# Keys and queries kept as rows and multiplied by the head projection in four row groups of the array

## The chip, the cores and the metric

One Trainium2 chip, one core of it. The metric is device time in microseconds (us) of one execution. The kernel before took 303.51 us (median of 3 runs, 302.3 to 303.71). The engines are named as in the profile: PE is the TensorE matmul, PEld its weight load, DVE the VectorE, ACT the ScalarE, POOL the GpSimd, SP the SyncE that issues most transfers.

## The reference

A layer with linear attention and a mixture of experts, on x of 8 sequences x 512 tokens x 128 features, all float32.

```python
qkv = x @ w_qkv                                   # 128 -> 3 * 128
q_proj = elu1(einsum('bhnd,hdf->bhnf', q, proj))  # 16 heads, 8 -> 32 features each
k_proj = elu1(einsum('bhnd,hdf->bhnf', k, proj))  # elu1(x) = x + 1 if x > 0 else exp(x)
kv = einsum('bhnf,bhnd->bhfd', k_proj, v)
z = 1 / (einsum('bhnf,bhf->bhn', q_proj, k_proj.sum(2)) + 1e-8)
attn = einsum('bhnf,bhfd->bhnd', q_proj, kv) * z
x = layernorm(x + attn @ w_out + b_out)
# experts: cosine scores against 8 expert vectors, the best two, softmax of the two
h = gelu(x @ W1[e] + b1[e]);  y = h @ W2[e] + b2[e]     # 128 -> 512 -> 128
x = layernorm(x + sum of the two chosen y, weighted)
```

## The kernel before

Tokens lie on partitions in four tiles of 128 per sequence (T = 4); features of all heads are 512 columns in four chunks of 128 (FC = 4), each chunk of four heads, whose 32 key or query components lie on 32 partitions. Each engine has its own instruction list, written out by hand, and they meet by semaphores alone; nothing reorders the lists.

**Prologue** (sequence 0). PE transposes the key and query halves of the weight (L662) and multiplies them by the block-diagonal projection (L668), which gives two folded 128x512 weights. ACT (L858, L860) and DVE (L1163, L1167) split each into a rounded high part and a low rest.

**Attention loop**, s = 1 to 7. Iteration s does the keys and queries of sequence s, the rest of the attention of r = s - 1, and the gate of q = s - 2; the POOL list is one further behind and scatters rows of o = s - 3.
- transpose_x (L525) and take_x (L804) give xT, the sequence with features on partitions. ACT (L806) and DVE (x_low, L941) split it too into high and low.
- keys and queries (L535, L546) call three (L516): high by high, high by low, low by high, each a 128x512 matmul in the one-pass type. keys gives features as columns of 128 tokens, queries gives 128 features as rows by 512 tokens; 24 such matmuls a sequence. Results fill the four PSUM banks of the two pairs. Half a sequence of keys is handed to ACT as soon as its pair of banks is full: exps (L808) does Exp (L812) and Relu (L813) on 1024 columns, and features (L952, DVE) makes min(exp, 1) + relu of them.
- sums (L565) multiplies key features by values and by ones, in four column groups of the array; mask_sums, transpose_sums and take_sums bring that into the form of two weights.
- denominators (L593), numerators (L580, four column groups), invert (L966, L968 on DVE), expand (L602), normalize_heads (L974), mix_x and mix_heads (L612, L619), row_statistics (L979 to L986), root_ln1 (a power on POOL, L379) and norm_rows (L990) give x2, the first layer norm.
- transpose_x2, gate (L640), square_norms (L843), guard_norms (L995), root_norm (a power on POOL, L383) and top_two (L1000 to L1027) choose the experts; the last of these makes member and its running sums. rank (L648, L650), place (L1040 to L1051) give each token and choice a row in a table sorted by expert.
- POOL then scatters x2 to these rows with indirect DMAs (L398), one per 128 tokens and choice: 8 a sequence, 64 in all. In iteration s, its list is: 4 first choices of o, root_norm(q), 2 second choices, root_ln1(r), 2 second choices. A second choice's first row waits until the first choices have landed, then an iota (L413) rewrites the row number.

**Expert tail.** 71 tiles (NT) of 128 sorted rows. SP loads tile i nine ahead (LOOK). PE transposes it (L723), does up (L731) and down (L748); DVE copies the transposed tile (L1237) and the expert's weight (L1249) and adds the bias (take_y, L1258) into one of YR = 12 buffers; ACT does the Gelu (L896); POOL scatters the result (L421). The first 25 tiles (N1) need only the rows of sequences 0 to 3; tile 25 and later wait in SP's list until all 64 scatters have landed (L297, L298). The rest of sequences 6 and 7 is woven in between the first tiles (PE_TAIL, ACT_TAIL, DVE_TAIL), on POOL in an order written out at L488 to L506: 24 row scatters and y 0 to 7 come before the plain run of y scatters. From tile 47 on, sequences are blended and normalised (C_AT), each after load_y has read the y rows back.

## Time and profile before

| | |
|---|---|
| median of the runs | 303.51 us |
| the profiled execution's own time | 303.1 us |
| its span on the core | 301.2 us |
| PE busy | 281.7 us, 94% |
| PEld busy | 253.1 us, 84% |
| DVE busy | 203.9 us, 68% |
| ACT busy | 192.2 us, 64% |
| POOL busy | 178.6 us, 59% |
| row scatter, issue to landing (median) | 2.4 us |
| load of a tile, issue to landing (median) | 1.9 us |

The span runs from the first to the last instruction; some 1.9 us lie around it. Busy is the time in which an engine had at least one instruction under way. A matmul of float32 appears as two records (its high and its low half). In rows of a timeline the first number is the start, the second the length until the last of the merged instructions ended; consecutive groups overlap, because a matmul's end is some 0.16 us behind the start of the next. The attention loop ends at about 132 us, the tail's plain tile loop at about 284 us.

### The profile page before, as it was taken

Reading aid. Unit: us, or ns where it says so; the run is one execution under the profiler, and the core shown is the slowest. Engines: PE = TensorE matmul, PEld = TensorE weight load, DVE = VectorE, ACT = ScalarE, POOL = GpSimd, SP = SyncE. Lnnn points to the kernel's source line nnn. Section 1 sums busy time; section 2 is a strip of 40 time slices with the busy share of each in tenths; the row PEclk is TensorE's granted clock in tenths of the full one; section 3 lists DMA queues with packets and bytes.
Section 4 is the critical chain, followed back from the end, with each engine's and each line's share of the span. In section 5 each row is a group of like instructions: output and inputs, shape, how many; then the busy total and the mean of one; then the engine's idle time right before and its main releaser. Section 6 shows DMA issues by size and latency. Waiting matters only on the chain.

```text
span 301.2 us, 9189 instructions
## 1 busy us (share of the span) xinstructions
PE 281.7 (94%) x2738; PEld 253.1 (84%) x2738; DVE 203.9 (68%) x786; ACT 192.2 (64%) x518; POOL 178.6 (59%) x204
## 2 busy tenths in 40 slices
PE   5999999999999999959999899999999999999970
PEld 3787878787878878748899889999999999999960
DVE  1586749596768988685766675544444688988851
ACT  4588496867776767836367446666556665778742
POOL 2500121677786776786766777777765547666741
PEclk9999999999999999997999999999999999999996
DMA  5990001011111010334311232444424534451341
GB/s 145 347 298 29 36 3 37 27 64 48 55 46 36 29 39 30 81 86 106 93 37 37 64 103 85 114 109 109 115 66 124 163 113 141 143 177 57 121 138 58
DMA packets 23556, 27.93 MB, mean 93 GB/s; under 512 B 4250, under 2 KB 16584, under 8 KB 23510
## 3 DMA queue, kind: packets, MB, share of 16 engines
q1 hardware_dynamic: 19190, 18.82, 21.7%
q0 software_dynamic: 4320, 8.53, 8.5%
q8 instruction: 24, 0.39, 0.5%
q14 instruction: 22, 0.18, 0.2%
HBM read 16.17 MB, written 11.62 MB: 92 GB/s over the span
## 4 chain that ended last, share of the span: by engine, by line
PE 63%; DVE 15%; POOL 8%; issue 7%; DMA 3%; DVEq 1%; ACT 1%; SPq 1%; ACTq 0%; POOLq 0%
PE pair L731 19%; PE pair L748 10%; PE bank L748 9%; POOL routed_rows L398 5%; DVE k_feat L952 3%; PE pair L517 3%; PE bank L565 3%; PE pair L518 2%; PE pair L519 2%; PE pair L723 2%; PE bank L593 2%; PE bank L640 2%; PE bank L531 2%; PE bank L580 1%; DVE q_feat L952 1%
## 5 line engine op out<-in xcount | busy, mean ns | idle before, releaser
L896 ACT ACTIVATE h<-pair,w_t 128x128 f32<-128x128 f32 x284 | 81.2, 369 | 53.3 <-PE pair L731 53.1
L421 POOL DMA_INDIRECT expert_rows<-y_sb,xt x71 | 72.0, 1015 | 35.9 <-DVE y_sb L1258 20.4
L398 POOL DMA_INDIRECT routed_rows<-x,slot_of x64 | 68.9, 1077 | 27.1 <-issue 21.1
L731 PE MATMUL pair<-xtT,w_t 128*128 128x128 f32 x568 | 76.0, 277 | 1.3 <-DVE w_t L1249 1.1
L731 PEld LDWEIGHTS pair<-xtT,w_t 128*128 128x128 f32 x568 | 69.0, 192 | 2.7 <-DVE w_t L1249 2.4
L1249 DVE COPY w_t<-w_sb 128x516 f32 x71 | 31.2, 440 | 23.4 <-issue 22.1
L748 PE MATMUL pair<-w_sb,h 128*128 x288 | 38.2, 276 | 0.4 <-ACT h L896 0.4
L748 PE MATMUL bank<-w_sb,h 128*128 x280 | 37.5, 277 | 0.0
L812 ACT ACTIVATE expo<-pair 128x1024 f32<-128x1024 f32 x32 | 33.0, 1031 | 4.8 <-DVE k_feat L952 2.4
L748 PEld LDWEIGHTS pair<-w_sb,h 128*128 128x128 f32 x288 | 35.0, 192 | 0.6 <-issue 0.6
L748 PEld LDWEIGHTS bank<-w_sb,h 128*128 128x128 f32 x280 | 34.0, 192 | 0.2
L813 ACT ACTIVATE relu<-pair 128x1024 f32<-128x1024 f32 x32 | 33.3, 1040 | 0.0
L379 POOL TENSOR_TENSOR rs<-ve,minus_half 128x4 f32<-128x4 f32 x8 | 11.2, 1400 | 32.2 <-DVE ve L986 32.2
L952 DVE SCALAR_TENSOR_TENSOR k_feat<-expo,relu 128x1024 f32<-128x1024 f32 x16 | 19.5, 1219 | 2.1 <-ACT relu L813 2.1
L1237 DVE COPY xtT<-pair 128x128 f32<-128x128 f32 x71 | 19.9, 281 | 0.8 <-PE pair L723 0.6
L723 PE MATMUL pair<-ident,xt 128*128 128x128 f32 x71 | 19.5, 274 | 0.6 <-DVE xtT L1237 0.6
L952 DVE SCALAR_TENSOR_TENSOR q_feat<-expo,relu 128x1024 f32<-128x1024 f32 x16 | 19.6, 1223 | 0.0
L1258 DVE TENSOR_TENSOR y_sb<-bank,w_sb 128x128 f32<-128x128 f32 x35 | 10.1, 288 | 10.9 <-PE bank L748 10.8
L1258 DVE TENSOR_TENSOR y_sb<-pair,w_sb 128x128 f32<-128x128 f32 x36 | 10.4, 288 | 10.3 <-PE pair L748 10.2
L905 ACT ACTIVATE z<-z,nm,rs 128x128 f32<-128x128 f32 x30 | 12.9, 497 | 6.3 <-DVE nm L1295 4.2
L383 POOL TENSOR_TENSOR inv_norm<-norm_c,minus_half 128x4 f32<-128x4 f32 x8 | 9.9, 1234 | 8.2 <-DVE norm_c L995 8.2
L517 PE MATMUL pair<-xT_hi,wq_hi 128*128 128x512 f32 x32 | 14.0, 437 | 0.1
(219 smaller groups left out, 507.8 us busy)
## 6 DMA issues: line engine op xcount, KB each, us to landing
xt<-routed_rows SPq DMA_DIRECT2D x71, 66.0 KB, 1.9
yb<-expert_rows SPq DMA_DIRECT2D x7, 512.0 KB, 3.4
x_tok<-in_L_attn_x_dram SPq DMA_DIRECT2D x8, 256.0 KB, 2.9
w_sb<-in_L_ffn_W_dram SPq DMA_DIRECT2D x1, 2048.0 KB, 9.5
out_dram<-z SPq DMA_DIRECT2D x7, 256.0 KB, 2.1
expert_rows<-y_sb,xt POOLq DMA_INDIRECT x71, 2.3
routed_rows<-x,slot_of POOLq DMA_INDIRECT x64, 2.4
routed_rows<-pad_rows SPq DMA_DIRECT2D x8, 66.0 KB
```

The lines of the kernel that those rows point to most:

```text
L398: pool.indirect_dma_start(out=xs_dram, out_offset=bass.IndirectOffsetOnAxis(ap=slot_of[:, s, t, k:k + 1], axis=0), in_=x2[:, s * T + t, :] ...
L421: pool.indirect_dma_start(out=y_dram, out_offset=bass.IndirectOffsetOnAxis(ap=xt_u[:, i % XR, D:D + 1], axis=0), in_=y_sb[:, i % YR, :], i ...
L517: nc.tensor.matmul(dst, w_hi, m_hi, start=start, stop=False)
L723: nc.tensor.transpose(B[2][:, 0:P], xt[:, i % XR, 0:D], ident[:, :]).then_inc(s_tT, 1)
L731: mm = nc.tensor.matmul(B[i % 2][:, cols(c)], w1_t[:, i % WR, cols(c)], xtT[:, i % 2, :], start=True, stop=True)
L748: mm = nc.tensor.matmul(B[3 + i % 2][:, 0:D], h[:, i % 2, cols(c)], rows[:, bass.ds(offset, D)], start=(c == 0), stop=(c == CH - 1))
L812: nc.scalar.activation(expo[:, i % 2, :], src, ACT.Exp)
L813: nc.scalar.activation(relu[:, i % 2, :], src, ACT.Relu).then_inc(s_relu, 1)
L896: ins = nc.scalar.activation(h[:, i % 2, cols(c)], B[i % 2][:, cols(c)], ACT.Gelu, bias=w1_t[:, i % WR, F + c:F + c + 1])
L952: nc.vector.scalar_tensor_tensor(out=dst.rearrange("p j n -> p (j n)"), in0=expo[:, i % 2, :], scalar=1.0, in1=relu[:, i % 2, :], op0=ALU. ...
L1249: nc.vector.tensor_copy(w1_t[:, i % WR, :], w1_flat[:, bass.ds(shift[i], CW)]).then_inc(s_w1_t, 1)
L1258: nc.vector.tensor_tensor(y_sb[:, i % YR, :], B[3 + i % 2][:, 0:D], flat[:, bass.ds(shift[i], D)], ALU.add)\
```

## The change

- The folded weights and all high and low splits go. key_rows and query_rows multiply the sequence by the key and query weights in full float32, one 128x512 matmul each, into banks 0 and 1 of the feature banks; ACT copies the results to kT and qT (take_keys, take_queries).
- keys multiplies kT by the projection: 16 matmuls, each with 32 rows of kT (one head chunk) by 128 tokens as stationary operand and that chunk's 32x128 projection block as moving operand; the four chunks use four row groups of the array and four banks. queries is 4 matmuls, projection block stationary, 512 tokens of qT moving, one row group and bank each. Key features now lie by chunk instead of by token tile.
- keys waits for the previous sequence's last exps and both copies and signals once; queries waits for both key exps and signals once.
- The lists of PE, ACT and DVE are reordered; values(s + 1) moves ahead of sums(s), top_two and normalize_heads ahead of features(s, 0), place and weigh forward, features(s, 2) behind mask_sums and norm_rows.
- The running sums of member (two DVE operations) become three more matmuls in rank.
- POOL's row scatters are numbered 0 to 63 and cut by ROWS_AT: 7 an iteration for four iterations, 8 in the last, 36 in the loop and 28 behind it (before 40 and 24). All rows of an iteration come ahead of root_ln1.
- x(0) is loaded ahead of the weights; YR goes from 12 to 16, Y_EARLY from 8 to 7.
- PE's tile 0 additionally waits until the last exps have read the banks that it writes.

```diff
-    YR = 12
+    YR = 16
...
-    Y_EARLY = 8
+    Y_EARLY = 7
+    ROWS_AT = (((0, 4), (4, 7)), ((7, 12), (12, 14)), ((14, 18), (18, 21)), ((21, 25), (25, 28)), ((28, 32), (32, 36)))
...
-        k_feat = sb("k_feat", [P, T, NF])
+        k_feat = sb("k_feat", [P, FC, N])
...
+        def group(c):
+            return slice(c * G, (c + 1) * G)
+        def feature_bank(c):
+            return pair[1 - c // 2][:, c % 2, :]
+        def head_block(c):
+            return proj_bd[group(c), c * HC:(c + 1) * HC, :].rearrange("p h f -> p (h f)")
...
+            load_x(0)
             sp.dma_start(wqkv_raw[:, :], w_qkv).then_inc(s_in_qkv, 16)
             sp.dma_start(proj_raw[:, :], proj_matrix.rearrange("h i f -> (h i) f")).then_inc(s_in_qkv, 16)
-            load_x(0)
...
             for s in range(SEQS):
                 r, q, o = s - 1, s - 2, s - 3
                 if o >= 0:
-                    first_choice(o, range(T))
+                    scatter_rows(*ROWS_AT[o][0])
                 if q >= 0:
                     root_norm(q)
                 if o >= 0:
-                    second_choice(o, range(0, 2))
+                    scatter_rows(*ROWS_AT[o][1])
                 if r >= 0:
                     root_ln1(r)
-                if o >= 0:
-                    second_choice(o, range(2, T))
-            first_choice(SEQS - 3, range(T))
+            scatter_rows(36, 40)
             root_norm(SEQS - 2)
-            second_choice(SEQS - 3, range(T))
+            scatter_rows(40, 44)
             scatter_y(0)
             root_ln1(SEQS - 1)
-            for i in range(1, 4):
+            scatter_rows(44, 48)
+            scatter_y(1)
+            scatter_rows(48, 52)
+            root_norm(SEQS - 1)
+            for i in range(2, 4):
                 scatter_y(i)
-            first_choice(SEQS - 2, range(T))
-            root_norm(SEQS - 1)
+            scatter_rows(52, 56)
             scatter_y(4)
-            second_choice(SEQS - 2, range(T))
-            scatter_y(5)
-            first_choice(SEQS - 1, range(T))
-            for i in range(6, 8):
+            scatter_rows(56, 60)
+            for i in range(5, 7):
                 scatter_y(i)
-            second_choice(SEQS - 1, range(T))
+            scatter_rows(60, 64)
...
+            def key_rows(s):
+                pe.wait_ge(s_xT_sb, s + 1)
+                if s == 0:
+                    pe.wait_ge(s_in_qkv, 32)
+                wait_if(pe, s_relu, 4 * s - 1)
+                nc.tensor.matmul(feature_bank(0), wqkv_raw[:, D:2 * D], xT[:, s % 2, :], start=True, stop=True)\
+                    .then_inc(s_kp, 1)
+            def query_rows(s):
+                pe.wait_ge(s_xT_sb, s + 1)
+                wait_if(pe, s_relu, 4 * s - 1)
+                nc.tensor.matmul(feature_bank(1), wqkv_raw[:, 0:D], xT[:, s % 2, :], start=True, stop=True)\
+                    .then_inc(s_qp, 1)
+            def keys(s):
+                pe.wait_ge(s_kT, s + 1)
+                pe.wait_ge(s_qT, s + 1)
+                wait_if(pe, s_relu, 4 * s)
+                if s == 0:
+                    pe.wait_ge(s_proj_bd, 1)
+                for t in range(T):
+                    for c in range(FC):
+                        mm = nc.tensor.matmul(feature_bank(c)[:, cols(t)], kT[group(c), cols(t)], head_block(c),
+                                              start=True, stop=True)
+                mm.then_inc(s_pre, 1)
+            def queries(s):
+                pe.wait_ge(s_relu, 4 * s + 2)
+                for c in range(FC):
+                    mm = nc.tensor.matmul(feature_bank(c), head_block(c), qT[group(c), :], start=True, stop=True)
+                mm.then_inc(s_pre, 1)
...
-                            mm = nc.tensor.matmul(B[5][c * G:(c + 1) * G, w * P:(w + 1) * P], rows, k_feat[:, t, cols(c)],
+                            mm = nc.tensor.matmul(B[5][c * G:(c + 1) * G, w * P:(w + 1) * P], rows, k_feat[:, c, cols(t)],
...
             def rank(s):
-                pe.wait_ge(s_member, 3 * s + 3)
+                pe.wait_ge(s_member, s + 1)
                 pe.wait_ge(s_dest, 14)
                 W = (T + 1) * E
-                nc.tensor.matmul(rank_bank(s)[:, 0:W], tri[:, :], member[:, 1:T + 2, :].rearrange("p t e -> p (t e)"),
+                nc.tensor.matmul(rank_bank(s)[:, 0:W], tri[:, :], member[:, T:2 * T + 1, :].rearrange("p t e -> p (t e)"),
                                  start=True, stop=False)
-                nc.tensor.matmul(rank_bank(s)[:, 0:W], ones_b[:, :],
-                                 member[:, T + 2:2 * T + 3, :].rearrange("p t e -> p (t e)"),
-                                 start=False, stop=True).then_inc(s_rank, 1)
+                for k in range(1, T + 1):
+                    mm = nc.tensor.matmul(rank_bank(s)[:, 0:W], ones_b[:, :],
+                                          member[:, T - k:2 * T + 1 - k, :].rearrange("p t e -> p (t e)"),
+                                          start=False, stop=(k == T))
+                mm.then_inc(s_rank, 1)
...
-            pe.wait_ge(s_in_qkv, 32)
-            for i in range(2):
-                mm = nc.tensor.transpose(B[6][:, cols(i)], wqkv_raw[:, cols(i)], ident[:, :])
-            mm.then_inc(s_wqkT_ps, 1)
             transpose_x(0)
-            pe.wait_ge(s_wqkT, 1)
-            pe.wait_ge(s_proj_bd, 1)
-            for i in (1, 0):
-                nc.tensor.matmul(B[7 if i else 5], wqkT[:, i, :], proj_bd[:, :, :].rearrange("p h f -> p (h f)"),
-                                 start=True, stop=True).then_inc(s_fold, 1)
+            keep_warm(6, B[0])
+            key_rows(0)
+            query_rows(0)
             values(0)
-            keep_warm(6, B[0])
-            pe.wait_ge(s_fold_lo, 1)
-            for i in range(2):
-                for j in range(2):
-                    keys(0, i, j)
+            keep_warm(2, B[0])
+            keys(0)
             pe.wait_ge(s_in_gate, 64)
             pe.wait_ge(s_sim, 5)
             nc.tensor.transpose(B[6][:, 0:P], wp_raw[:, :], ident[:, :])
             nc.tensor.matmul(B[6][:, P:P + E], sim_n[:, :], ident[0:E, 0:E], start=True, stop=True)
             nc.tensor.matmul(B[6][:, P + E:P + E + E * CH], b1_rows[:, :], ident[0:E * CH, 0:E * CH],
                              start=True, stop=True).then_inc(s_cols_ps, 1)
-            pe.wait_ge(s_fold_lo, 2)
-            for j in range(2):
-                queries(0, 0, j)
             pe.wait_ge(s_v_tok, 1)
             transpose_x(1)
-            for j in range(2):
-                queries(0, 1, j)
             pe.wait_ge(s_cols, 1)
             nc.tensor.matmul(B[7][:, 0:E], wp_raw[:, :], simT[:, :], start=True, stop=True).then_inc(s_gfold, 1)
+            keep_warm(8, B[5])
+            queries(0)
+            values(1)
             sums(0)
             for s in range(1, SEQS):
                 r, q = s - 1, s - 2
-                values(s)
-                for j in range(2):
-                    keys(s, 0, j)
+                key_rows(s)
                 transpose_sums(r)
                 if q >= 0:
                     transpose_x2(q)
-                for j in range(2):
-                    keys(s, 1, j)
+                query_rows(s)
                 if q >= 0:
                     gate(q)
+                keys(s)
                 denominators(r)
                 numerators(r)
-                for j in range(2):
-                    queries(s, 0, j)
                 expand(r)
                 mix_x(r)
-                for j in range(2):
-                    queries(s, 1, j)
-                mix_heads(r)
                 if s + 1 < SEQS:
                     transpose_x(s + 1)
+                queries(s)
+                mix_heads(r)
                 if q >= 0:
                     rank(q)
+                if s + 1 < SEQS:
+                    values(s + 1)
                 sums(s)
...
-                wait_if(act, s_pre, 4 * (s - 1))
+                wait_if(act, s_mix_x, s - 1)
                 nc.scalar.activation(xT[:, s % 2, :], B[4], ACT.Copy).then_inc(s_xT_sb, 1)
-                act.wait_ge(s_xT_sb, s + 1)
-                nc.scalar.activation(xT_hi[:, s % 2, :], xT[:, s % 2, :], ACT.Copy).then_inc(s_xT_hi, 1)
+            def take_keys(s):
+                act.wait_ge(s_kp, s + 1)
+                wait_if(act, s_pre, 2 * s - 1)
+                nc.scalar.activation(kT[:, :], feature_bank(0), ACT.Copy).then_inc(s_kT, 1)
+            def take_queries(s):
+                act.wait_ge(s_qp, s + 1)
+                wait_if(act, s_pre, 2 * s)
+                nc.scalar.activation(qT[:, :], feature_bank(1), ACT.Copy).then_inc(s_qT, 1)
             def exps(s, i):
-                act.wait_ge(s_pre, 4 * s + i + 1)
+                act.wait_ge(s_pre, 2 * s + i // 2 + 1)
                 wait_if(act, s_feat, 4 * s + i - 1)
                 src = pair[1 - i % 2][:, :, :].rearrange("p j n -> p (j n)")
...
             for s in range(1, SEQS):
                 r, q = s - 1, s - 2
                 take_values(s)
+                take_keys(s)
+                take_sums(r)
                 if q >= 0:
                     take_x2(q)
-                take_sums(r)
-                exps(s, 0)
+                take_queries(s)
                 if q >= 0:
                     square_norms(q)
+                exps(s, 0)
                 take_numerators(r)
                 exps(s, 1)
-                exps(s, 2)
                 if q >= 0:
                     gap_to_tanh(q)
                 if s + 1 < SEQS:
                     take_x(s + 1)
+                exps(s, 2)
                 exps(s, 3)
...
-                nc.vector.tensor_tensor(member[:, 1:T + 1, :], chosen[:, :, 0, :], chosen[:, :, 1, :], ALU.add)\
+                nc.vector.tensor_tensor(member[:, T:2 * T, :], chosen[:, :, 0, :], chosen[:, :, 1, :], ALU.add)\
                     .then_inc(s_member, 1)
-                dve.wait_ge(s_member, 3 * s + 1)
-                nc.vector.tensor_tensor(member[:, T + 3:2 * T + 3, :], member[:, 0:T, :], member[:, 1:T + 1, :], ALU.add)\
-                    .then_inc(s_member, 1)
-                dve.wait_ge(s_member, 3 * s + 2)
-                nc.vector.tensor_tensor(member[:, T + 5:2 * T + 3, :], member[:, T + 3:T + 5, :],
-                                        member[:, T + 5:2 * T + 3, :], ALU.add).then_inc(s_member, 1)
...
             for s in range(1, SEQS):
                 r, q = s - 1, s - 2
+                if q >= 0:
+                    guard_norms(q)
                 invert(r)
                 if q >= 0:
-                    guard_norms(q)
+                    top_two(q)
+                normalize_heads(r)
                 features(s, 0)
-                normalize_heads(r)
-                if q >= 0:
-                    top_two(q)
                 features(s, 1)
                 row_statistics(r)
-                if s + 1 < SEQS:
-                    x_low(s + 1)
-                features(s, 2)
+                if q >= 0:
+                    place(q)
                 mask_sums(s)
                 norm_rows(r)
                 if q >= 0:
-                    place(q)
+                    weigh(q)
+                features(s, 2)
                 features(s, 3)
-                if q >= 0:
-                    weigh(q)
                 if q == EARLY - 1:
                     first_list()
```

## Rows read from the trace of the kernel before

**Rows 1.** Stretches: length, busy (xcount) of PE, PEld, DVE, ACT, POOL; clock, DMA, GB/s

```profile
97.20:113.20 16.00, 15.93 (x181) 13.20 (x181) 14.71 (x64) 11.70 (x25) 11.07 (x11) 1.00 0.11 35
185.00:260.00 75.00, 75.00 (x671) 74.85 (x671) 45.92 (x169) 46.82 (x164) 50.17 (x50) 1.00 0.39 113
```

**Rows 2.** Timeline of PE over one period: start, us, what

```profile
97.21 1.08 PE L565 MATMUL bank<-k_feat,v_tok 128*32 128x128 f32 x32
...
100.01 0.48 PE L517 MATMUL pair<-wk_hi,xT_hi 128*128 128x512 f32 x1
...
101.49 0.38 PE L572 MATMUL bank<-ident,kv_m 128*128 128x128 f32 x2
...
104.57 1.08 PE L593 MATMUL bank<-q_feat,ks_w 128*32 128x128 f32 x32
105.47 1.04 PE L580 MATMUL bank<-q_feat,kv_w 128*32 128x512 f32 x8
106.44 0.50 PE L517 MATMUL pair<-xT_hi,wq_hi 128*128 128x512 f32 x1
...
113.21 1.06 PE L565 MATMUL bank<-k_feat,v_tok 128*32 128x128 f32 x29
```

**Rows 3.** Timeline of POOL, same period

```profile
98.67 1.42 POOL L379 TENSOR_TENSOR rs<-ve,minus_half 128x4 f32<-128x4 f32 x1 [2.09 <-DVE ve L986]
...
106.97 0.97 POOL L398 DMA_INDIRECT routed_rows<-x,slot_of  x1 [0.30 <-issue]
107.96 1.49 POOL L383 TENSOR_TENSOR inv_norm<-norm_c,minus_half 128x4 f32<-128x4 f32 x1
...
114.66 1.42 POOL L379 TENSOR_TENSOR rs<-ve,minus_half 128x4 f32<-128x4 f32 x1 [1.99 <-DVE ve L986]
```

**Rows 4.** Timeline of DVE, same period

```profile
103.33 0.16 DVE L1056 TENSOR_TENSOR nf_a<-pos,e_cap 128x8 f32<-128x8 f32 x1
...
106.13 0.28 DVE L966 TENSOR_SCALAR den<-bank 128x128 f32<-128x128 f32 x1
...
109.68 0.25 DVE L1000 TENSOR_TENSOR scores<-bank,inv_norm 128x16 f32<-128x16 f32 x2
...
111.93 1.22 DVE L952 SCALAR_TENSOR_TENSOR k_feat<-expo,relu 128x1024 f32<-128x1024 f32 x1
113.07 0.89 DVE L979 BATCH_NORM_STATS2 st<-bank 128x6 f32<-128x128 f32 x4
```

**Rows 5.** PE and PEld under way at once, in 0.02 us of L593

```profile
104.60:104.62 0.02, 0.02 (x5) 0.02 (x8) 0.02 (x1) 0.02 (x1) 0.02 (x1) 1.00 0.00 0
```

**Rows 6.** Groups of instructions: count, busy us, mean ns, idle before

```profile
L731 PE MATMUL pair<-xtT,w_t 128*128 128x128 f32 x568 | 76.0, 277 | 1.3 <-DVE w_t L1249 1.1
L731 PEld LDWEIGHTS pair<-xtT,w_t 128*128 128x128 f32 x568 | 69.0, 192 | 2.7 <-DVE w_t L1249 2.4
L806 ACT ACTIVATE xT_hi<-xT 128x512 fp32r<-128x512 f32 x8 | 5.0, 631 | 0.3
L831 ACT ACTIVATE num<-bank 128x512 f32<-128x512 f32 x8 | 4.8, 600 | 4.3 <-PE bank L580 4.3
```

**Rows 7.** Timeline of ACT: last relu of sequence 0 and of sequence 7

```profile
20.11 1.02 ACT L813 ACTIVATE relu<-pair 128x1024 f32<-128x1024 f32 x1
...
130.57 1.02 ACT L813 ACTIVATE relu<-pair 128x1024 f32<-128x1024 f32 x1
```

**Rows 8.** Stretches at the hand-over to the tail

```profile
132.50:135.00 2.50, 1.20 (x7) 0.73 (x7) 1.85 (x7) 0.87 (x3) 1.99 (x3) 1.00 0.31 84
135.00:137.00 2.00, 1.86 (x8) 1.74 (x8) 1.48 (x5) 0.08 (x1) 1.50 (x2) 0.58 0.43 101
```

**Rows 9.** Timeline, tail: last row scatter; first blend on DVE

```profile
183.62 0.97 POOL L398 DMA_INDIRECT routed_rows<-x,slot_of  x1 [0.30 <-issue]
...
236.62 0.35 DVE L1269 SCALAR_TENSOR_TENSOR z<-yb,probs,x 128x128 f32<-128x128 f32 x1
```

**Rows 10.** Timeline of PE in the prologue

```profile
5.71 3.52 PE L668 MATMUL bank<-proj_bd,wqkT 128*128 128x512 f32 x4
```

92 lines of the change are left out of this document (29 added, 63 removed).

## Prediction

> **What bounds the kernel now.** I read the stretches first. In the tail PE is busy 75.00 of 75.00 us; in a period of the attention loop it is busy 15.93 of 16.00, while ACT has 11.70, DVE 14.71 (with 3 us of a list that only one period has) and POOL 11.07 [rows 1]. So PE is full in both stages, and the change touches the loop. The timeline of PE says what fills the 16.00 us between two starts of sums (97.21 and 113.21): a burst of six 128x512 matmuls takes 1.48 us (100.01 to 101.49), and there are four bursts, two of keys and two of queries: 5.91 us of the period [rows 2].
>
> PE is not alone. The timelines of POOL and DVE show a ring of the same length [rows 3, 4]: root_ln1 98.67 to 100.09; six row scatters to 107.96, 1.31 us each; root_norm to 109.45; top_two from 109.68 to 111.93; one features, 1.14; row statistics from 113.07, after which the next root_ln1 starts at 114.66. That adds up to 16.0 with no hole in it. POOL's 2.0 us of waiting before root_ln1 is no slack: it waits for DVE, which waited for POOL. A gain on PE alone would therefore be lost to this ring; what the change does to both has to be priced.
>
> **PE, per period.** Removed: 5.91. Added:
> - key_rows and query_rows, full float32, 128x512. Not in the loop today. Lower end: L580, four matmuls of that size in four column groups, 105.47 to 106.44 = 0.97 for the bundle and, without the hand-over, about 0.87 [rows 2]; one alone streams the same columns. Upper end: two of them in the prologue took 5.71 to 9.07, 1.68 each [rows 10], at a time when all PE records are twice as long as later. In the loop PE is never idle, so I take 0.87: 1.74 together.
> - keys, 16 matmuls 128x128 in four row groups. No row of before has row groups. Nearest: L593, 16 matmuls in four column groups, 104.57 to 105.47 = 0.90 [rows 2]. Upper end: no overlap. A full-array float32 matmul of 128 columns costs 0.22: L731 is 76.0 us busy in 71 bursts of four, 1.07 each, of which the last 0.18 lies under the next group, as L593's does (1.08 long, 0.90 to the next start) [rows 2, 6]. 16 x 0.22 = 3.5. I take 0.90.
> - queries, 4 matmuls 128x512: 0.95 by L580, 3.5 without overlap. I take 0.95.
> - rank, three more 40-column matmuls: 0 to 0.3, I take 0.15.
>
> Sum: 16.00 - 5.91 + 1.74 + 0.90 + 0.95 + 0.15 = 13.83.
>
> Why the lower ends: in 0.02 us of L593 eight weight loads and five matmuls are under way at once [rows 5]. The array works on several groups at a time for loads as well as products, and these row groups write four different banks. What is not shown is that row groups do as column groups do.
>
> The Trainium skill speaks on both sides. TensorEngine Tiling (Array Packing), section Key Properties, says that tiles load and multiply independently of each other; TensorE: Matmul & The Clock Gate, section Measured speedup vs the span model, gives four row tiles with 512 columns 3.07 times instead of four, by which an estimate for queries is 4 x 0.87 / 3.07 = 1.13 instead of 0.95, 0.2 us more a period.
>
> **PE's waits.** I walk the new list from the end of queries(s - 1), steps that stay with their length in the same timeline (sums 1.9, denominators 0.9, numerators 0.95 [rows 2, 4], and a tile's four 128-column matmuls 0.9 as above): mix_heads 0.9, rank 0.4, values 0.9, sums 1.9: 4.1. key_rows 5.0, transposes 5.7, query_rows 6.6, gate 7.6 (the copy of qT is ready at 7.3, hidden), keys 8.5, denominators 9.4, numerators 10.4. expand then waits for den and reciprocal, 9.6 + 1.3 = 10.95: 0.55 of waiting. expand 11.95, mix_x 13.2, transpose_x 13.6. exps(s, 1) starts after the numerators' copy at 11.1 and ends at 12.95, in time. queries ends at 14.55. With 0.1 for hand-overs a period is 14.65.
>
> ACT: -0.55 (the high copy), + 2 x 0.55 (kT, qT; L831 and L806 are such copies, 600 and 631 ns, of which 0.5 to 0.55 until the next starts) [rows 6]. 12.3 busy. Its idle time covers this, but it is thinner: exps(s, 0) starts only with keys complete (8.6) and exps(s, 2) with queries complete, then 3.7 until exps(s, 3) is done; sums of 4.1 covers that.
>
> DVE: x_low -0.6, member -0.4; free except in its order, next.
>
> **The ring, per period.** root_ln1 1.42, four rows instead of six 5.25, root_norm 1.4, top_two 2.25 - 0.4 = 1.85, and now normalize_heads 0.6 and both features 2.3 in it, statistics 1.6, hand-overs 0.2: 14.6. Two rows leave (-2.6), two DVE operations enter (+1.75), two leave (-0.4). The rows behind root_norm (3, at most 4: 5.2) fit into the 6.4 us of DVE work. So both rings come out at 14.6 to 14.65. Special periods: s = 4 has five rows ahead of root_norm, +1.3; s = 5's list (103.33 to 106.13, 2.8 us) [rows 4] now stands in front of guard_norms and invert of s = 6, of which 1.1 is not covered; s = 7 begins with an iota and its wait, +1.0.
>
> **The loop.** Before: last relu of sequence 0 starts at 20.11, of sequence 7 at 130.57, 110.5 for seven periods [rows 7]. After: s = 1 has no gate (1.0), no x2 transposes (0.4), no rank (0.4) and no POOL work: 13.8 - 1.8 + 0.4 of waits = 12.4. Six at 14.65 = 87.9 and 3.4 for the special ones: 103.7, rounded up to 104.0 for steps that I walked without jitter. Gain 6.5 us.
>
> **Prologue.** x lands about 0.9 earlier (SP issues it first), the fold goes (3.4 us of PE) [rows 10], but key_rows and query_rows are as long as the fold at that clock, and queries(0) stands behind the eight warming matmuls and both key exps. My walk has the last relu of sequence 0 at 20.2 against 20.11. I take 0; bounds 1 us slower, 2 faster.
>
> **Hand-over.** Today gate runs at a granted clock of 0.58, between the two levels of 2.4 and 1.2 GHz, after a stretch of 2.5 us of which PE stood still for 1.3 [rows 8], partly because six rows and an iota on POOL had delayed root_ln1. With all of iteration 7's rows ahead of it and no values(8), denominators can start 4.4 after the last relu instead of 5.6: gain 1.2; the clock may well fall again, so I take nothing for it.
>
> **Tail.** Per tile nothing changes. But POOL has 28 rows and 7 y's (35 x 1.31 = 46) to do instead of 24 and 8 (42). Walking its list from root_ln1(6), the last row starts at 179.4, against 183.62 [rows 9]: only 4 us earlier while PE is 7.7 earlier. A tile takes 1.9 (75.00 us for 671 matmul records, 17 a tile) [rows 1]; the first blend is at tile 47, so PE wants tile 25 at 236.6 - 1 - 22 x 1.9 = 193.8 now and 186 then. Landing (2.4) and load (1.9) put it at 184 to 185 with SP's issues. root_norm(7) also comes 1 us late for top_two(7). I take +0.5; bounds 0 to 3. YR = 16 covers the larger backlog: y 7 lands at about 182, and its buffer is wanted again by y 23 at 187. load_y(0) lands some 8 us before 236.6 [rows 9], so in time.
>
> **Sum.** 6.5 + 0 + 1.2 - 0.5 = 7.2. The profiled execution took 303.1 (span 301.2 and 1.9 around it), the median of the runs is 303.5, so the two may be used alike. 303.1 - 7.2 = 295.9.
>
> **Rival 1, slower: the row groups take their weights in turn.** The stationary operand of keys is 128 columns wide, where L593's was 32. If a load of 128 columns holds the load path whatever its rows, keys needs 32 loads (high and low of 16), and by L731 two loads go with each 0.22 us matmul, 0.11 each: 3.5 us, 2.6 more than taken; queries has 8 loads, 0.9, mostly under its products, but the in-order start of its halves can cost 0.4. All of it is on the PE ring, in front of exps(s, 0). A period is 17.65, seven give +21, and 295.9 + 20 = 316; with no overlap at all (+5.1 a period) 331. For it: weight loads of L731 are under way nearly as long as its products (69.0 against 76.0) [rows 6], and no row shows a 32-row load. Against: rows 5. It decides from 1.0 us a period on, that is keys longer than 1.9 us.
>
> The skill's TensorE: Matmul & The Clock Gate, section LDWEIGHTS, says "A 32×128 weight load takes the same time as a 128×128 weight load"; if such loads do not overlap either, that is this rival.
>
> **Rival 2, a small gain or none: the ring holds.** The POOL-DVE ring has every step that it needs and two more of DVE's in it. If a row costs 1.5 instead of 1.31, or if tile 25 comes 3 us late, 4 to 6 us of the 7.2 go: 299 to 302. For it: the ring is as full as PE now. Against: -2.6 of rows is a count.
>
> **Rival 3, faster than forecast.** PE's 13.83 reached in full, prologue 2 us better: 303.1 - 110.5 + 96 + 1 - 3 = 287 to 291. Against: both rings have to lose their waits.
>
> **Chances.** Forecast, 291 to 299: 0.60. Rival 2: 0.16, of which 0.11 still faster by over 0.5% (1.5 us, about what can be told from no change) and 0.05 within. Rival 3: 0.05. Rival 1: 0.19, slower throughout. Faster 0.76, same 0.05, slower 0.19. The range leaves out the fastest corner and most of rival 1, whose lower end (keys about 2.2 us) gives 304: 290 to 304. The forecast's own range is 291 to 299.
>
> **What would show it.** keys and queries at 0.9 to 1.1 us each, as bundles in PE's timeline (3.5 is rival 1); key_rows at 0.87; starts of sums 14.4 to 15.0 apart; expand waiting about 0.5 for DVE; root_ln1 to root_ln1 as long as PE's period, with four rows ahead of root_norm; s = 4, 6, 7 longer by about 1; the last relu at 124; the last row scatter at 179 and a pause of PE at most 1 us at tile 25. I am wrong if periods stay near 16, or if PE stands still in the tail for more than 2 us.

## The result, and the profile after

The changed kernel took 299.84 us (median of 6 runs, 298.94 to 301.5); the kernel before, run beside it, 302.88 (6 runs, 302.3 to 303.71). The ratio is 0.9899, with an interval of 0.9873 to 0.9925. The forecast was 295.9: the sign was right, and the gain is 3.0 us instead of 7.2, less than half. The profiled span fell from 301.2 to 298.0, so the trace shows 3.2 us of gain. Reading its landmarks against the same ones of before splits it:

| from | to | before | after | gain |
|---|---|---|---|---|
| start | last relu of sequence 0 | 20.11 | 21.95 | -1.84 |
| there | last relu of sequence 7 | 110.46 | 106.06 | 4.40 |
| there | last start of down | 153.02 | 149.99 | 3.03 |
| there | end of the span | 17.6 | 20.0 | -2.4 |

Both relus stand in ACT's timeline, and the last down of both kernels further below. The two relus of after:

```profile
21.95 1.09 ACT L829 ACTIVATE relu<-pair 128x1024 f32<-128x1024 f32 x1
...
128.01 1.04 ACT L829 ACTIVATE relu<-pair 128x1024 f32<-128x1024 f32 x1
```

Top of the page of after: busy us and share per engine, and the granted clock in 40 slices of 7.45 us.

```profile
span 298.0 us, 9585 instructions
PE 273.0 (92%) x2926; PEld 235.7 (79%) x2926; DVE 196.6 (66%) x760; ACT 195.3 (66%) x523; POOL 175.0 (59%) x204
PEclk9959999999999999999999999999999999999977
```

The third slice (14.9 to 22.4 us) has a granted clock of five tenths, and the last two have seven. The view of stretches, with the columns of [rows 1], shows one steady period (from key_rows to key_rows), the prologue, and the hand-over to the tail:

```profile
52.43:67.77 15.34, 14.80 (x208) 10.74 (x204) 11.56 (x43) 12.43 (x25) 9.86 (x11) 1.00 0.18 50
13.00:15.00 2.00, 0.55 (x3) 0.55 (x4) 1.97 (x7) 1.89 (x4) 0.00 (x0) 0.76 1.05 311
15.00:19.00 4.00, 4.00 (x18) 2.17 (x18) 1.94 (x6) 0.06 (x1) 0.00 (x0) 0.50 1.06 292
133.00:135.00 2.00, 2.00 (x28) 1.16 (x21) 1.46 (x4) 1.97 (x7) 1.39 (x3) 1.00 0.53 105
```

A period is 15.34 us, where it was 16.00 [rows 1] and 14.65 was forecast. (The period shown ahead of the prediction is one of the shorter ones: the starts of sums before are 15.99 to 16.01 us apart three times and 16.39 or 16.40 three times.) The hand-over no longer has the clock of 0.58 [rows 8]: it is 1.00, and gate takes 1.12 us there. In the prologue the clock has fallen to 0.50, the lower of its two levels (1.2 of 2.4 GHz), where no fall was priced.

PE's timeline over the same period, to be read as [rows 2], start to start:

```profile
52.43 1.12 PE L542 MATMUL pair<-xT,wqkv_raw 128*128 128x512 f32 x2
53.40 0.38 PE L587 MATMUL bank<-ident,kv_m 128*128 128x128 f32 x2
...
54.14 1.02 PE L548 MATMUL pair<-xT,wqkv_raw 128*128 128x512 f32 x2
55.00 1.18 PE L656 MATMUL bank<-gate_w,x2T 128*128 128x136 f32 x8
56.11 1.17 PE L559 MATMUL pair<-proj_bd,kT 32*128 32x128 f32 x32
57.22 1.08 PE L608 MATMUL bank<-q_feat,ks_w 128*32 128x128 f32 x32
...
59.70 1.16 PE L617 MATMUL bank<-inv_den,spread 128*128 128x128 f32 x8 [0.54 <-DVE inv_den L976]
...
62.63 1.14 PE L566 MATMUL pair<-qT,proj_bd 32*128 32x512 f32 x8
63.70 1.16 PE L635 MATMUL bank<-wo_c,attnT 128*128 128x128 f32 x8
64.69 0.18 PE L664 MATMUL bank<-member,tri 128*128 128x40 bf16 x1
```

key_rows (L542) takes 0.97, query_rows (L548) 0.86, keys (L559) 1.11, queries (L566) 1.07, and expand (L617) waits 0.54 for the reciprocal, as walked. Rival 1 is out: the row groups do overlap. A weight load of 32x128 for keys has a median of 187 ns in the trace, one of 128x128 in the tail of 192; 32 such loads would make 6.0 us in turn and lie in 1.11. The Trainium skill, TensorE: Matmul & The Clock Gate, section LDWEIGHTS, says that the loads of both shapes take the same time: 187 against 192 ns agrees, but the time of one load is not the time of a bundle.

The prologue on PE:

```profile
11.24 0.66 PE L527 MATMUL bank<-ident,x_tok 128*128 128x128 f32 x4
14.45 0.59 PE L694 MATMUL bank<-simT,wp_raw 128*128 128x8 f32 x2 [2.56 <-ACT simT L876]
14.90 1.95 PE L674 MATMUL bank<-ident 128*128 128x128 f32 x8
16.78 2.09 PE L566 MATMUL pair<-qT,proj_bd 32*128 32x512 f32 x8
18.80 2.08 PE L533 MATMUL bank<-wqkv_raw,xT 128*128 128x128 f32 x8
```

PE stands still for 2.56 us until ACT has copied simT, and that copy stands behind both exponentials of the keys. Then the eight warming transposes take 1.95 us, queries 2.09, values 2.08: twice their lengths elsewhere. Before, the bursts of keys kept PE at work until 13.41 us and those of queries from 14.29 to 17.57, and no pause between them was longer than 0.3.

And the end of the tail, PE's timeline:

```profile
278.00 1.15 PE L756 MATMUL pair<-w_sb,h 128*128 x8 [0.42 <-ACT h L910]
...
287.19 0.77 PE L793 MATMUL bank<-x,ident 128*128 128x128 f32 x2 [2.81 <-DMA yb<-expert_rows]
...
288.18 0.63 PE L795 MATMUL bank<-yb,diag 128*128 128x128 f32 x2
```

The same place of the kernel before:

```profile
283.59 1.15 PE L748 MATMUL pair<-w_sb,h 128*128 x8 [0.42 <-ACT h L896]
...
291.76 0.46 PE L785 MATMUL bank<-x,ident 128*128 128x128 f32 x2 [1.77 <-DMA yb<-expert_rows]
292.06 0.39 PE L786 MATMUL bank<-yb,diag 128*128 128x128 f32 x2
```

The last down starts 5.6 us earlier than before (278.00 against 283.59), yet the span ends only 3.2 earlier. The wait for the reloaded expert rows is 1.0 us longer, and the six groups of the blend then run at 0.63 instead of 0.39 each. This part was not in the forecast at all.

### The profile page after: what moved, and what is told of

Same layout as the page of the kernel before. It is cut to its first block, busy times and chain, and to the rows that moved or that the text cites. A ratio compares the mean times of both kernels' runs of the same rounds, so it can differ in the third digit from the quotient of the medians.

```text
span 298.0 us, 9585 instructions
## 1 busy us (share of the span) xinstructions
PE 273.0 (92%) x2926; PEld 235.7 (79%) x2926; DVE 196.6 (66%) x760; ACT 195.3 (66%) x523; POOL 175.0 (59%) x204
## 4 chain that ended last, share of the span: by engine, by line
PE 79%; DVE 9%; issue 3%; DMA 2%; ACT 2%; POOL 2%; DVEq 1%; SPq 0%; ACTq 0%; POOLq 0%
PE pair L739 20%; PE pair L756 10%; PE bank L756 9%; PE bank L580 4%; PE pair L566 3%; PE bank L617 3%; PE bank L627 3%; PE bank L533 3%; PE bank L635 3%; PE pair L542 3%; PE pair L559 3%; PE bank L608 2%; PE bank L656 2%; DVE inv_den L976 2%; PE pair L729 2%
## 5 line engine op out<-in xcount | busy, mean ns | idle before, releaser
L418 POOL DMA_INDIRECT routed_rows<-x,slot_of x64 | 70.3, 1098 | 23.3 <-issue 16.2
L1243 DVE COPY w_t<-w_sb 128x516 f32 x71 | 32.6, 460 | 22.4 <-issue 21.5
L388 POOL TENSOR_TENSOR rs<-ve,minus_half 128x4 f32<-128x4 f32 x8 | 8.4, 1051 | 40.2 <-DVE ve L994 40.2
L960 DVE SCALAR_TENSOR_TENSOR q_feat<-expo,relu 128x1024 f32<-128x1024 f32 x16 | 18.9, 1217 | 3.9 <-ACT relu L829 3.9
L960 DVE SCALAR_TENSOR_TENSOR k_feat<-expo,relu 128x1024 f32<-128x1024 f32 x16 | 18.9, 1217 | 1.9 <-ACT relu L829 1.9
L617 PEld LDWEIGHTS bank<-inv_den,spread 128*128 128x128 f32 x64 | 7.7, 191 | 10.7 <-DVE inv_den L976 10.7
L617 PE MATMUL bank<-inv_den,spread 128*128 128x128 f32 x64 | 9.2, 286 | 4.3 <-DVE inv_den L976 4.3
```

The source lines that it names most:

```text
L418: pool.indirect_dma_start(out=xs_dram, out_offset=bass.IndirectOffsetOnAxis(ap=slot_of[:, s, t, k:k + 1], axis=0), in_=x2[:, s * T + t, :] ...
L617: mm = nc.tensor.matmul(B[7][:, cols(t)], spread[:, t, :], inv_den[:, :], start=True, stop=True)
L960: nc.vector.scalar_tensor_tensor(out=dst.rearrange("p j n -> p (j n)"), in0=expo[:, i % 2, :], scalar=1.0, in1=relu[:, i % 2, :], op0=ALU. ...
L1243: nc.vector.tensor_copy(w1_t[:, i % WR, :], w1_flat[:, bass.ds(shift[i], CW)]).then_inc(s_w1_t, 1)
```

## The experiments

**The early warming: does the fallen clock make the late prologue?**

The edit puts 24 warming transposes ahead of the wait for simT and takes away the eight behind it.

```diff
+            keep_warm(24, B[5])
             pe.wait_ge(s_cols, 1)
             nc.tensor.matmul(B[7][:, 0:E], wp_raw[:, :], simT[:, :], ...).then_inc(s_gfold, 1)
-            keep_warm(8, B[5])
```

> The changed kernel with 24 warming transposes ahead of PE's wait for the copy of simT, and none behind it (changed kernel: 8 behind). In the changed kernel PE stands still for 2.6 us there, the granted clock is then 0.50 until about 20.8, and the eight transposes (1.88), queries(0) (2.02) and values(1) (2.0) run at twice their length, with ACT idle for 4.0 us in front of exps(0, 2). Theory (the fallen clock after the pause, and warming behind the pause instead of in it, made the prologue late): clock 1.00 throughout, queries(0) starts at about 14.9, last relu of sequence 0 at 18.3 to 18.9 instead of 21.95, and the whole kernel 3.0 to 3.6 us faster than the changed one, ratio to the kernel before about 0.979. Rival A (transposes do not hold the clock up): clock falls all the same, last relu at 20 to 20.5 because the eight left the path, gain about 1.5. Rival B (the prologue is hidden by something later, the gain is given back at tile 25 or at the hand-over): last relu early, but total within 1 us of the changed kernel.

Measured: 295.6 us (294.15 to 296.3, 5 runs), ratio 0.9743 (0.9717 to 0.9769). PE's timeline of the prologue, and then two stretches:

```profile
11.46 2.78 PE L674 MATMUL bank<-ident 128*128 128x128 f32 x24
...
14.41 1.14 PE L566 MATMUL pair<-qT,proj_bd 32*128 32x512 f32 x8
```

```profile
13.00:15.00 2.00, 2.00 (x22) 1.61 (x20) 1.97 (x7) 1.53 (x4) 0.00 (x0) 1.00 1.05 313
15.00:19.00 4.00, 4.00 (x82) 2.95 (x74) 2.99 (x8) 3.38 (x7) 0.00 (x0) 1.00 1.05 293
```

The clock stays at 1.00 through the same wait, queries takes 1.14 instead of 2.09, and the last relu of sequence 0 starts at 18.64 instead of 21.95; the loop ends 4.1 us earlier (123.95 against 128.01). The gain of 4.2 us is above the 3.0 to 3.6 expected: 3.3 of it lie in the prologue, 0.4 in the iteration s = 1 behind it. It is shown that the pause in the array and what stands behind it, not the new operations, cost the prologue. The edit does two things, and the next run takes them apart. With both, the prologue is 1.5 us faster than before (18.64 against 20.11).

**No warming at all there: are the eight transposes behind the pause of use?**

```diff
-            keep_warm(8, B[5])
```

> The changed kernel without the 8 warming transposes behind the wait for simT's copy. Theory (the clock has already fallen when they run, so they only cost their own 1.88 us and lift nothing in time): clock 0.50 from about 14.5 on as before, queries(0) 1.9 us earlier, but still 2.0 long; last relu of sequence 0 at about 20.0; total 1.5 to 1.9 us faster than the changed kernel, ratio about 0.984. Rival (they are what brings the clock back at 20.8, so without them sums(0) and the next iteration run at half clock too): gain under 0.5 us or a loss.

Measured: 301.57 us (299.6 to 301.94), ratio 0.9936 (0.9909 to 0.9963). queries(0) starts 1.85 us earlier and still takes 2.02 at a clock of 0.50; the last relu of sequence 0 starts at 20.11, that of sequence 7 at 126.84, 1.2 us earlier than after. So of the 3.3 us by which the early warming brought that first relu forward, 1.8 are the eight transposes at the fallen clock, and 1.5 are the clock itself. That part was as expected, and the whole time was not: expected were 1.5 to 1.9 us of gain, and the median is 1.7 above the one of after, with ratios whose intervals overlap. The profiled execution has a span of 297.8, since the part behind the last down is 20.4 us here (PE waits 3.24 us for the expert rows, and blends at the fallen clock). It is the fastest of the five, with a mean granted clock of 0.976; three of them took 301.57 to 301.94 us at 0.963 or 0.964, and where they lost the rest is not shown. So a gain of 1 us in the loop can be gone in the end part. That the eight transposes are in the wrong place is seen in the prologue, not in the time.

**The keys' matmuls in another order: is it the alternation of row groups that makes them overlap?**

```diff
-                for t in range(T):
-                    for c in range(FC):
+                for c in range(FC):
+                    for t in range(T):
```

> The changed kernel with keys' two loops exchanged: the four matmuls of one row group follow each other, then the next group's. The work is the same; matmuls of different row groups now stand four apart in the queue. Theory (the gain of row groups is overlap of neighbours in an in-order queue): keys takes 16 x 0.22 = 3.5 us, at most the ends of the groups overlap (2.7 to 3.5), in place of 1.11, each period 1.6 to 2.4 longer, total 11 to 17 us slower than the changed kernel, near 313. Rival (row groups run from a window of the queue, whatever the order): keys stays below 1.5 and the total within 3 us.

Measured: 314.07 us, one run, span 312.3. Timeline of PE:

```profile
60.92 2.82 PE L559 MATMUL pair<-proj_bd,kT 32*128 32x128 f32 x32
63.67 1.08 PE L608 MATMUL bank<-q_feat,ks_w 128*32 128x128 f32 x32
```

The same 16 matmuls take 2.75 us from start to start instead of 1.11 when neighbours share a row group. Each period is 1.65 us longer, and the kernel, by this one execution, slower than before. This is near to what Rival 1 would have looked like; whether the overlap is there depends on the order of two loops.

**Doubled queries, side by side and apart: how long is a bundle, and how long the hand-over?** In the first kernel the bundle is issued twice in a row:

```diff
-                for c in range(FC):
-                    mm = nc.tensor.matmul(feature_bank(c), head_block(c), qT[group(c), :], ...)
+                for _ in range(2 if s else 1):
+                    for c in range(FC):
+                        mm = nc.tensor.matmul(feature_bank(c), head_block(c), qT[group(c), :], ...)
```

> The four row-group matmuls of the queries' projection are issued twice, one bundle right behind the other, for s from 1 on (only the second is counted; the values are the same). Measures the bundle alone. Theory (hand-overs): between two groups of the same kind nothing is handed over, so a second bundle costs about what the forecast had, 0.87 to 0.95 us from start to start. Rival (the bundle itself is 1.07 long, wherever it stands): the second bundle costs 1.07. In either case the periods grow from 15.3 to about 16.3 us.

In the second the first copy stands ahead of mix_heads and the second behind it:

```diff
-                queries(s)
+                queries(s, False)
                 mix_heads(r)
+                queries(s)
```

> The same doubled bundle, but the first copy stands ahead of the four matmuls of mix_heads and the second behind them, so that the array changes between row groups and whole columns two times more. Theory (hand-overs of 0.1 to 0.2 us at each change): the added copy and its changes cost 1.15 to 1.3 us in the steps of PE. Rival (the bundle is 1.07 long wherever it stands, changes cost nothing): 1.07, as with the two side by side.

Each was run once (306.04 and 308.93 us), so only the lengths in the timelines are used. PE's timeline with the bundles side by side:

```profile
64.93 2.00 PE L567 MATMUL pair<-qT,proj_bd 32*128 32x512 f32 x16
66.86 1.16 PE L636 MATMUL bank<-wo_c,attnT 128*128 128x128 f32 x8
67.86 0.18 PE L665 MATMUL bank<-member,tri 128*128 128x40 bf16 x1
```

and with the bundles apart:

```profile
65.54 1.14 PE L566 MATMUL pair<-qT,proj_bd 32*128 32x512 f32 x8
66.61 1.16 PE L636 MATMUL bank<-wo_c,attnT 128*128 128x128 f32 x8
67.70 1.14 PE L566 MATMUL pair<-qT,proj_bd 32*128 32x512 f32 x8
68.78 0.19 PE L665 MATMUL bank<-member,tri 128*128 128x40 bf16 x1
```

Two bundles side by side take 1.93, so the second costs 1.93 - 1.07 = 0.86; with mix_heads the stretch is 2.93, against 2.06 in after. Apart, the stretch is 3.24: 1.18 more than after. The added 0.32 is the price of two more changes between row groups and whole rows. By the starts, some 0.21 of it lie behind a row-group bundle (1.07 against 0.86) and 0.1 ahead of the next (mix_heads 1.09 against 0.99). So the product time of four row groups was forecast well (0.86 against the 0.87 of one full matmul: the overlap is complete), and the hand-overs, for which the walk had 0.1 in all, were not. The Trainium skill, TensorE: Matmul & The Clock Gate, section Measured speedup vs the span model, gives four row tiles 3.07 times instead of four; by 4 x 0.87 / 1.07 these runs show 3.3 for a bundle alone among other work, and by 4 x 0.87 / 0.86 four times for one that follows its like; for this kernel the measured lengths decide.

**The old order of GpSimd under the new operations, and the new order under the old ones.** First the changed kernel with the row scatters and root_ln1, root_norm in the order of before (six rows in front of the norm; in the tail eight expert rows early and the row lists as they were).

```diff
                 if o >= 0:
-                    scatter_rows(*ROWS_AT[o][0])
+                    scatter_rows(8 * o, 8 * o + 4)
                 if q >= 0:
                     root_norm(q)
                 if o >= 0:
-                    scatter_rows(*ROWS_AT[o][1])
+                    scatter_rows(8 * o + 4, 8 * o + 6)
                 if r >= 0:
                     root_ln1(r)
+                if o >= 0:
+                    scatter_rows(8 * o + 6, 8 * o + 8)
...
```

> The changed kernel with POOL's list as in the kernel before: per iteration 4 rows, root_norm, 2 rows, root_ln1, 2 rows, so six rows between root_ln1 and root_norm, and the tail's list as before with 24 rows behind the loop and y 0 to 7. Theory (the ring over POOL and DVE would bind with six rows): ring = 1.04 + six rows 7.9 + root_norm 1.05 + top_two 1.85 + normalize_heads 0.6 + two features 2.3 + statistics 1.6 + 0.3 = 16.6 in s = 4 to 7 instead of 15.0 to 15.9, together 3 to 5 us more in the loop, partly given back in the tail because four rows fewer wait there; total 2 to 4 us slower than the changed kernel, about the time of the kernel before. Rival (PE alone binds, POOL has slack): within 1 us of the changed kernel.

Measured: 303.55 us (302.05 to 304.54, 10 runs), ratio 0.9997 (0.997 to 1.0024). What DVE waited for from 67.00 to 133.50 us (total, times, longest):

```profile
DVE scores L1009 <- POOL inv_norm L392: 8.5, 4, 2.3
```

and in after from 66.00 to 128.00:

```profile
DVE scores L1008 <- POOL inv_norm L392: 1.0, 1, 1.0
```

From key_rows to key_rows it is 15.35 us at s = 3 and 16.20, 16.38 and 16.37 from s = 4 on: the ring holds the loop, and with the old order of GpSimd the rest of the change is worth nothing. That rest holds the new lists of PE, ACT and DVE too, and by the sum of the ring in the prediction the list of DVE puts more work into the ring (normalize_heads and one more features) than it takes out. Whether the new operations would gain something with DVE's old list as well was not tested. Then the kernel before with the new lists alone:

```diff
-    YR = 12
-    Y_EARLY = 8
+    YR = 16
+    Y_EARLY = 7
+    ROWS_AT = (((0, 4), (4, 7)), ((7, 12), (12, 14)), ((14, 18), (18, 21)), ((21, 25), (25, 28)), ((28, 32), (32, 36)))
...
```

> The kernel before, folded weights and all, with GpSimd's part of the change alone: its rows in the new lists (16 expert-row buffers, 7 expert rows scattered early). Theory (both engines were full in the loop): TensorE holds the period at 16.0 us by itself, and nothing is gained: 302.5 to 304, ratio 0.997 to 1.003, periods of 16.0. Rival (the ring of GpSimd and VectorE alone set the 16.0 us, and the changed kernel gains by its queues): most of the change's 3 us come with this edit: 300 to 301, periods of 15.6 or less.

Measured: 305.28 us (304.71 to 306.28, 10 runs), ratio 1.0054 (1.0036 to 1.0073), slower than the 302.5 to 304 expected. The starts of sums are where they were, 15.97 to 16.74 us apart (before 15.99 to 16.40), so PE holds them by itself, and GpSimd's relief is worth nothing in the loop. The profile has the last relu of sequence 7 at 130.22 instead of 130.57 and still ends 1.5 us later. Its trace shows a place for that, PE's rank of sequence 7 in the tail, and a stretch behind it:

```profile
166.54 0.19 PE L648 MATMUL bank<-member,tri 128*128 128x40 bf16 x1 [1.25 <-DVE member L1027]
```

```profile
170.00:172.00 2.00, 2.00 (x12) 2.00 (x11) 0.58 (x2) 0.25 (x2) 1.40 (x2) 0.50 0.19 66
```

In the new list root_norm(7) stands behind more row scatters (it starts at 163.09, before at 161.48), DVE's scores wait 1.23 for it, and PE waits for member; before, PE had no wait there. Behind the wait the clock falls to 0.50, and two bursts of a tile take 1.7 and 1.6 us instead of 0.9. In after the same wait is 0.84 us, and the clock stays at 1.00. This is read from one trace, not tested by an edit. The two halves of the change are worth 0 and -1.6 us alone and 3.0 together.

**A shorter list for s = 4, with both warmings.** Two kernels: the early warming and 64 instead of 48 warming transposes ahead of the last blend; and the same with four rows instead of five in the list of s = 4.

```diff
-            keep_warm(2 * WARM, B[7])
+            keep_warm(2 * WARM + 16, B[7])
```

> 24 warming transposes ahead of the wait for the similarity columns instead of 8 behind it, and 64 warming transposes ahead of the last blend instead of 48. Theory: the changed kernel's end part is longer because the last blend waits 2.8 us on an idle array for the reloaded expert rows and its six groups of matmuls then run at 0.63 us each instead of 0.39; 16 more transposes (0.1125 us each, 1.8 us) cover the wait, and the end part becomes 1.0 to 1.4 us shorter than with the early warming alone: 294.0 to 294.6 us, ratio to before about 0.970. Rival: the rows land late by themselves and the store behind the blend waits for the other half (SyncE's queue) anyway: no gain over 295.6.

```diff
-    ROWS_AT = (((0, 4), (4, 7)), ((7, 12), (12, 14)), ...)
+    ROWS_AT = (((0, 4), (4, 7)), ((7, 11), (11, 14)), ...)
```

> The kernel with both warmings and GpSimd's rows of the sequence before last moved so that the first list of the seven holds four rows instead of five. Theory: GpSimd's order sets the fourth period (15.91 us, VectorE waited 1.00 for the norms behind a fifth row); with four rows ahead of it that period falls to 15.1 to 15.3 and the time by 0.5 to 0.8 against both warmings alone. Rival: the fourth period is PE's own, or what is saved is lost at the seventh, whose norm stands behind a longer list: no difference (within 0.3).

Measured: 294.46 us (294.26 to 294.85, 5 runs), ratio 0.9708 (0.9682 to 0.9734); with four rows 294.68 (294.3 to 294.88), 0.971 (0.9684 to 0.9736). The end of the first on PE:

```profile
275.47 7.15 PE L674 MATMUL bank<-ident 128*128 128x128 f32 x64
283.24 0.46 PE L793 MATMUL bank<-x,ident 128*128 128x128 f32 x2 [0.61 <-DMA yb<-expert_rows]
283.53 0.39 PE L794 MATMUL bank<-yb,diag 128*128 128x128 f32 x2
```

The pause is 0.61 us and the blend's groups take 0.39. The median is 1.1 us below that with the early warming alone, as expected, but the two intervals overlap (0.9717 to 0.9734), and the profiled spans are both 292.7: the clock of the blend is shown, its worth in the time only likely. The fourth row list gave nothing, the rival's outcome. POOL's timeline in after shows why something was expected:

```profile
69.07 1.99 POOL L418 DMA_INDIRECT routed_rows<-x,slot_of  x1 [0.30 <-issue]
...
74.90 1.05 POOL L392 TENSOR_TENSOR inv_norm<-norm_c,minus_half 128x4 f32<-128x4 f32 x1
```

Five rows, one of them 1.99 long, delay the norm, DVE's scores wait 1.00 for it, and from last relu to last relu s = 4 takes 15.91. But the stretch behind it is 14.78: the two make 30.69. With four rows they are 15.34 and 15.34, and the sum is 30.68. PE's starts of key_rows say why: they are 15.35 apart at s = 4 and at s = 5, in after too. The late step on POOL and DVE moved a relu; PE had work queued and never waited for it.

For s = 6 and s = 7 the relus look alike (15.86 and 14.90), and there it is another matter. PE's expand of s = 6 in after:

```profile
106.24 1.16 PE L617 MATMUL bank<-inv_den,spread 128*128 128x128 f32 x8 [1.05 <-DVE inv_den L976]
```

DVE's list in front of the reciprocal makes PE wait 1.05 us instead of 0.54; key_rows to key_rows is 15.85, and that is not given back. The last stretch is short because s = 7 has no transpose_x ahead of its queries.

**The wait of 0.54 us in each period: can it be covered?** Once by the transposes of the next x, once by moving the denominators ahead of the keys; both with both warmings.

```diff
+                if s + 1 < SEQS:
+                    transpose_x(s + 1)
                 expand(r)
                 mix_x(r)
-                if s + 1 < SEQS:
-                    transpose_x(s + 1)
                 queries(s)
```

> Both warmings (24 transposes ahead of the wait for the similarity columns, 64 ahead of the last blend), and in each period the four transposes of the next sequence's x stand ahead of expand instead of behind mix_x. Theory: TensorE's wait of 0.54 us for the reciprocal, once in each period, is then covered by the 0.53 us of transposes; the period falls from 15.34 to 14.8, the time by 2.8 to 3.4 us against both warmings alone (294.5): 291.1 to 291.7. Rival (GpSimd's ring is next): the periods with five rows ahead of the norm (s = 4) and with the list in front (s = 6) stay at 15.9 and are no longer paid back by the period behind them: a gain of 1.0 to 2.0 us.

Measured: 297.69 us (296.08 to 298.28, 6 runs), ratio 0.9794 (0.9762 to 0.9825): slower than both warmings alone by 3.2, outside either expectation. PE's timeline, s = 4:

```profile
69.27 1.04 PE L595 MATMUL bank<-q_feat,kv_w 128*32 128x512 f32 x8
72.19 0.63 PE L527 MATMUL bank<-ident,x_tok 128*128 128x128 f32 x4 [1.89 <-DVE scores L1008]
72.66 1.06 PE L617 MATMUL bank<-inv_den,spread 128*128 128x128 f32 x8
```

transpose_x has a wait of its own: it writes the bank that gate filled, and so waits until DVE has read the scores. In its old place that wait was over; two steps earlier it is not (5.5 us in five times over the loop), it stands on PE in front of expand, and it puts the ring of POOL and DVE back on PE. s = 4 now takes 16.62 and is not made good (15.47 behind it). The theory had priced the work moved and not its wait.

```diff
-                keys(s)
                 denominators(r)
+                keys(s)
                 numerators(r)
```

> Both warmings, and in each period the denominators stand ahead of the keys' projection instead of behind it. Theory: the reciprocal then has 1.1 us more, and TensorE's wait of 0.54 us for it goes; but the exponentials of the keys start 0.9 us later and queries waits for them (relu(s, 1) would end some 0.4 us after TensorE gets there), so the period falls only to 15.1 to 15.3: 293 to 294.3 us. Rival: ScalarE catches up and the whole 0.54 us a period is gained, 291.5.

Measured: 294.66 us (293.95 to 295.25, 6 runs), ratio 0.9706 (0.9679 to 0.9732), no gain over both warmings alone. PE's timeline:

```profile
70.10 1.16 PE L617 MATMUL bank<-inv_den,spread 128*128 128x128 f32 x8
71.72 0.38 PE L625 MATMUL bank<-bo,ones_b 3*128 3x512 bf16 x1 [0.47 <-ACT num L848]
```

The period is 15.40, not the 15.1 to 15.3 expected. The wait for the reciprocal is gone, and the next step waits 0.47 for ACT's copy of the numerators, which stands behind the exponentials of the keys, now started later. The rival falls, the theory held in direction but named queries as the step that waits; it is mix_x. With both warmings alone that copy starts at 70.62 and mix_x at 72.18, so the chain by ACT had about 1 us to spare. Counted from key_rows, the copy now starts 0.95 later (7.75 against 6.80), and expand, with mix_x behind it, 0.5 earlier (6.79 against 7.27): nothing is left to spare. Two chains bind here, one behind the other.

## Why the prediction missed

In the profile 7.2 us were forecast and 3.2 measured. Of the 4.0 between them 1.8 are the prologue, 2.1 the loop and 2.4 the part behind the last down, a term that the sum did not have; the hand-over and the tail gave 2.3 more than forecast.

**The clock in the prologue, forecast 0.** Missed by 1.8 us, and the failed step is a sentence of the walk: queries(0) "stands behind the eight warming matmuls and both key exps". I counted the wait and not what the wait does. With the bursts of queries gone, PE has nothing to do for 2.56 us; the clock fell, and everything up to the first sums took twice as long. The two edits of the warming show it: without the eight transposes behind the pause the last relu of sequence 0 starts at 20.11, as before, and without the pause as well at 18.64. The bounds given were 1 us slower and 2 faster, and 1.8 slower lies outside them.

**The period, forecast 14.65, measured 15.34.** By terms, start to start:

| | forecast | measured |
|---|---|---|
| key_rows, query_rows | 1.74 | 1.83 |
| keys | 0.90 | 1.11 |
| queries | 0.95 | 1.07 |
| steps that stay, with rank | 10.24 | 10.79 |
| expand's wait | 0.55 | 0.54 |
| the rest of the walk (hand-overs 0.1) | 0.27 | in the steps |

The removed part and the wait were right. Mis-sized were the hand-overs. The largest single piece, 0.32 for the pair of changes around queries, is measured by the doubled bundles. Of the 0.55 on the steps that stay, mix_heads (0.99 for 0.89) belongs to that pair; gate and transpose_x, which now stand in front of row-group bundles, are 0.09 longer each, x2's transposes 0.13, expand, which starts on an idle array, 0.10. These are readings of two traces, not tested one by one. I had copied each unchanged step with the length it had next to its old neighbours.

**The special periods, forecast 3.4.** From last relu to last relu the six periods from s = 2 on sum to 91.93, where six at 15.34 make 92.04, and 91.3 was forecast: this error hid most of the one before. s = 4 (forecast +1.3) cost nothing, as its late step never reached PE. s = 6 (+1.1) cost 0.5, the longer wait of expand. s = 7 (+1.0) cost nothing: its expand waits 0.54 like the others, and from key_rows to the last relu it takes 13.69 instead of the 14.13 of s = 3, since it has no transpose_x, which the forecast had left in. The failed step is to add a delay of the ring to a period that PE sets: at 15.34 on PE a ring of 14.6, as forecast, has 0.7 to catch up in each period.

**s = 1, forecast 12.4, measured 14.13.** Of the 1.7 us, 0.4 is the fallen clock (13.70 with the early warming), 0.73 is a wait of keys(1) for the copy of qT, which gate covers in all later periods and which s = 1 does not have, and the rest is hand-overs and an arithmetic that took steps away from 13.8 and gave back too little of the walk's waits.

**The hand-over to the tail, forecast 1.2, and the tail, forecast -0.5.** Together they gave 3.0 instead of 0.7. Denominators start 4.21 us behind the last relu (forecast 4.4; before 6.6, not the 5.6 I had read), so 2.4 of the 3.0 lie ahead of them. The clock, for which I took nothing, stays at 1.00. The last row scatter starts at 181.14 (forecast 179.4), before 183.62 [rows 9], and PE has no pause at tile 25.

**Behind the last down, not in the forecast: -2.4.** POOL's last expert-row scatter starts 2.36 us behind the last down in after as in before (2.37). What differs is its landing: SP issues the loads of the last rows 3.36 us behind that scatter's start (before 2.42; 2.53 with the early warming; 3.93 without warming). With PE idle for 2.8 us the clock falls and costs 1.3 more (from the first matmul of this blend to the last store's issue 5.05 us, before 3.72). Why the landing differs by a microsecond between executions stays open; no run was made for it.

**The sum.** Forecast 6.5 + 0 + 1.2 - 0.5 + 0 = 7.2; measured 2.6 at the end of the loop, prologue included, + 3.0 - 2.4 = 3.2 in the profile. Rival 2 had the right size (299 to 302) for another reason: its ring did not hold the loop, and the changed kernel with the old order of GpSimd shows what it looks like when it does, 303.55. That PE and the ring had to be shortened together was right: the new order of GpSimd alone gains nothing, and neither does the change without it, with the new list of DVE in the ring.

## What to carry to other kernels

A change that takes work off a full engine makes holes where that engine was full by accident; walk the prologue and the end for pauses of TensorE and put the warming work in front of a wait, not behind it (4.2 us here for one step moved and lengthened, and 294.46 us with both ends covered, against 302.88 to 303.7 before). Price a step that stays by its new neighbours as well as by its length, and a step that is moved by the waits that it carries. A step that is late on an engine with slack costs nothing unless the bounding engine waits for it (s = 4); where that engine waits longer, it counts (s = 6). Read this from the starts on the bounding engine, not from those on another.
